# Cross attention with a feed-forward layer: the second maxima tile behind the fourth score tile in two of eight steps

### What does this kernel compute?

```python
# B, N, C = 2, 512, 512; L = 1024 context rows; 16 heads of 32
q = _w8a8_linear(x, wq, bq).reshape(B, N, H, D).transpose(0, 2, 1, 3)   # x: layer-normed
k = (cond @ wk.T + bk).reshape(B, L, H, D).transpose(0, 2, 1, 3)
v = (cond @ wv.T + bv).reshape(B, L, H, D).transpose(0, 2, 1, 3)
scores = jnp.einsum('bhnd,bhld->bhnl', q, k) * inv_sqrt_d + mask[:, None]
attn = jax.nn.softmax(scores, axis=-1)
o = jnp.einsum('bhnl,bhld->bhnd', attn, v)
o = o.transpose(0, 2, 1, 3).reshape(B, N, C)
x = x + _w8a8_linear(o, wo, bo)
x = x + ffn(layernorm(x))          # gate, silu, up, down; hidden size 1408
```

### What was edited?

In steps 3 and 5 of every group that still has maxima tiles to make, the second maxima tile is issued behind the fourth score tile; the weighted values follow as before. Ring places, banks and the order on the other engines stay as they are.

```diff
         SUM_LC = 2
         TURN_LC = 4
+        LATE = (SUM_LC + 1, TURN_LC + 1)
         HOLD = 1
...
                             scores(g, lc, (0,))
                             next_unit()
                             scores(g, lc, (1, 2))
-                            if not with_sums:
+                            if not with_sums and lc not in LATE:
                                 next_unit()
                             scores(g, lc, (3,))
+                            if lc in LATE:
+                                next_unit()
                             if quad(g, lc) >= 1:
                                 weighted_values(*divmod(quad(g, lc) - 1, LC))
```

### Where does the old version spend its time?

One profiled execution on the slowest core, in us unless ns is written; L12 is line 12 of the kernel. 1 busy time (PEld: TensorE's weight loads), 2 busy tenths in 40 slices (PEclk: granted clock), 3 DMA queues, 4 the chain that ended last, 5 costly groups with the idle time before them and its releaser, 6 DMA issues.

```text
span 477.6 us, 6950 instructions
## 1 busy us (share of the span) xinstructions
PE 467.3 (98%) x2390; PEld 302.3 (63%) x2390; DVE 364.4 (76%) x486; ACT 263.1 (55%) x465; POOL 238.2 (50%) x131
## 2 busy tenths in 40 slices
PE   8999899999999999999999999999999999999996
PEld 5888588677555454545544454534478778888884
DVE  3689887997988788978879898789967468483325
ACT  4486986221677576666757796667824223222220
POOL 3004211903489888787978878797022122222320
PEclk9999999999999999999999999999999999999999
DMA  5999997998768937090642800040244424436412
GB/s 188 308 340 406 366 278 251 301 282 320 154 182 183 281 80 164 3 217 26 143 101 61 183 2 1 1 132 2 67 150 137 134 85 151 154 142 218 137 63 91
DMA packets 44389, 77.41 MB, mean 162 GB/s; under 512 B 5280, under 2 KB 13504, under 8 KB 44352
## 3 DMA queue, kind: packets, MB, share of 16 engines
q1 hardware_dynamic: 44064, 76.41, 54.0%
q10 hardware_dynamic: 288, 0.52, 0.3%
HBM read 57.95 MB, written 18.87 MB: 161 GB/s over the span
## 4 chain that ended last, share of the span: by engine, by line
PE 77%; DVE 13%; DMA 4%; ACT 3%; issue 2%; SPq 0%; DVEq 0%; ACTq 0%
PE ps L880 13%; PE ps L902 13%; PE ps L852 12%; PE ps L777 8%; PE ps L778 8%; PE ps L987 4%; PE ps L988 4%; DVE neg_m L1441 4%; PE ps L801 3%; PE ps L689 2%; PE ps L690 2%; PE ps L691 2%; DMA raw<-in_ctx_t 2%; PE ps L812 2%; DVE kq_lo L1415 1%
## 5 line engine op out<-in xcount | busy, mean ns | idle before, releaser
L1441 DVE TENSOR_REDUCE neg_m<-ps 128x1 f32<-128x1024 f32 x128 | 149.9, 1216 | 25.0 <-PE ps L852 24.8
L1190 ACT ACTIVATE p_t<-ps 128x512 f32<-128x512 f32 x256 | 138.7, 596 | 44.4 <-PE ps L880 40.7
L1774 POOL TENSOR_TENSOR p_sum<-p_sum,p_t 128x1024 f32<-128x1024 f32 x44 | 105.5, 2410 | 3.2 <-ACT p_t L1190 0.7
L880 PE MATMUL ps<-q_st,k_st 97*128 97x512 f32 x256 | 95.3, 424 | 0.9 <-ACT p_t L1190 0.9
L1774 POOL TENSOR_TENSOR p_sum<-p_t 128x1024 f32<-128x1024 f32 x29 | 70.1, 2419 | 31.8 <-ACT p_t L1190 26.8
L852 PE MATMUL ps<-k_st,q_st 96*128 96x512 f32 x256 | 83.9, 409 | 0.9 <-DVE kq_lo L1415 0.2
L880 PEld LDWEIGHTS ps<-q_st,k_st 97*128 97x128 f32 x256 | 47.5, 188 | 49.7 <-ACT p_t L1190 35.7
L777 PE MATMUL ps<-xt_hi,k_st 128*128 128x512 f32 x176 | 68.8, 391 | 0.0
L778 PE MATMUL ps<-xt_lo,k_st 128*128 128x512 f32 x176 | 68.5, 389 | 0.0
L902 PE MATMUL ps<-p_t,v_gr 128*32 128x512 f32 x512 | 68.2, 604 | 0.1
L1718 POOL TENSOR_TENSOR v_st<-v_st,bv_bc 128x512 f32<-128x512 f32 x16 | 20.1, 1283 | 88.4 <-DVE qin L1386 34.6
(11 more groups left out here) (143 smaller groups left out, 664.3 us busy)
## 6 DMA issues: line engine op xcount, KB each, us to landing
k_st<-k_hi_d SPq DMA_DIRECT2D x16, 512.0 KB, 6.8
mask_sb<-in_mask SPq DMA_DIRECT2D x3, 2048.0 KB, 13.0
w_int<-in_w_gate SPq DMA_DIRECT2D x22, 256.0 KB, 2.6
w_int<-in_w_up SPq DMA_DIRECT2D x22, 256.0 KB, 3.0
w_int<-in_w_down SPq DMA_DIRECT2D x22, 256.0 KB, 3.6
k_hi_d<-kq_hi SPq DMA_DIRECT2D x16, 256.0 KB, 7.2
k_lo_d<-kq_lo SPq DMA_DIRECT2D x16, 256.0 KB, 8.5
v_d<-v_st SPq DMA_DIRECT2D x16, 256.0 KB, 10.6
```

What stands on the lines that cost most here:

```text
L880: mm = pe.matmul(ps[:, bank, :], k_st[g % SLOTS][0:rows, j, P * lc:P * lc + P], q_st[g % SLOTS][0:rows, j, :], start=True, stop=not with_mask)
L1190: act.activation(p_t[:, q % 4, j, :], ps[:, score_bank(q, j), :], ACT.Exp).then_inc(exp_done, 1)
L1441: dve.tensor_reduce(neg_m[:, g % 2, nt, j:j + 1], ps[:, bank:bank + 2, :], AX_XY, ALU.max, negate=True).then_inc(max_read, 1)
L1774: pool.tensor_tensor(total, former, p_t[:, q % 4, hs, :], ALU.add).then_inc(added_pool, 1)
```

### How long did it take before?

| | |
|---|---|
| time, median of 3 runs | 479.26 us (478.56 to 479.57) |
| profiled execution, its own time | 479.51 us |
| its span in the profile | 477.6 us |
| TensorE matmul busy | 467.3 us (98%) |
| VectorE busy | 364.4 us (76%) |
| ScalarE busy | 263.1 us (55%) |
| GpSimd busy | 238.2 us (50%) |
| granted TensorE clock, mean | 0.999 of full speed |

### What was expected?

The prediction took TensorE to set the pace, with a stall to win in the thirteen reordered steps. Its terms, -1.2 - 0.25 + 0.3 = -1.15 us, gave 478.1 us, range 477.3 to 479.0.

### Did it help?

The kernel needs nearly the same time, 0.36% less.

| | before | after |
|---|---|---|
| time, median of 22 runs | 478.77 us | 477.13 us |
| span of the profiled execution | 477.6 us | 476.0 us |
| its own time | 479.51 us | 477.79 us |

The ratio is 0.9964, with a 95% interval of 0.9953 to 0.9975: the change makes the kernel faster by 1.2 to 2.3 us, and the medians differ by 1.64 us.

A forecast was written before the change was run, and what follows sets the result against it.

The forecast's parts named there:

- Step 3, behind the sums: Behind the sums: in a 0.45 us stall the fourth score tile wins 0.23 us; six groups, about 1.2 us.
- Step 5, behind the turned output: Behind the turned output: hole about 0.3 us, only about 0.05 us a time remains, 0.25 us over five groups.
- Group 0: Without sums or turned output, its two steps lose about 0.15 us each, waiting for the first exp.

### Why the prediction missed

Forecast was 478.1 us (477.3 to 479.0), a gain of 1.15 us; measured were 477.13 us and a gain of 1.64 us (1.63 us in the trace of the attention). The direction and the main mechanism were right, the size too small, and the time fell below the range. Of the distance of 0.97 us, 0.49 us is the kernel before itself: its median was 479.26 us in the 3 runs that the forecast started from, and 478.77 us in all 22 runs, these three among them; no term of the sum stands for that. From 478.77 us the same sum would have given 477.62 us. The other 0.48 us are terms of the sum.

**The main cause.** In each step TensorE makes four score tiles and, for the row maxima of the next group, two maxima tiles. TensorE set the pace, and in two steps of a group it waited for the two PSUM banks of the second maxima tile: behind the sums for VectorE's reduction, behind the turned output for VectorE's reading of it. The fourth score tile was ready earlier and needed neither; put ahead, it is computed within the wait. Each half was run alone: with the new order behind the sums alone the attention took 1.35 us less (ratio 0.9980, 0.9966 to 0.9993), behind the turned output alone 0.44 us less (ratio 0.9988, 0.9973 to 1.0004, the whole time by itself not clear of none), together 1.63 us.

**Step 3, behind the sums: forecast -1.2 us, measured -1.11 us.** Right but for one group. The forecast was that the fourth score tile fits into the wait in six groups, in one of them less well, and that nothing takes its 0.23 us back. Four groups won just that. Group 5 won 0.09 us, because ScalarE puts a scaling of the output (0.80 us) ahead of the first exp and the fourth score tile's load is held up by 0.85 - 0.47 = 0.38 us, two loads taking 0.47 us where nothing waits; from the timeline of the changed kernel:

```profile
269.54 0.80 ACT L1214 ACTIVATE o_sb<-o_sb,rounds,qin 128x512 f32<-128x512 f32 x1
...
270.03 0.42 PEld L881 LDWEIGHTS ps<-q_st,k_st 97*128 97x128 f32 x2
...
270.88 0.19 PEld L881 LDWEIGHTS ps<-q_st,k_st 97*128 97x128 f32 x1 [0.42 <-ACT p_t L1193]
```

Group 6, which the forecast counted in full, won 0.08 us; with this half alone it won 0.24 us, and the other half alone cost it 0.16 us. There the sums wait for VectorE's copy of the quantized output, turned for the output projection, and that copy stands behind an addition of VectorE; counted from the start of the span, the addition started 1.21 us earlier than before but took 2.63 us in place of 2.46 us, since GpSimd's addition beside it had come forward by only 1.04 us. The copy (line 1545; its tile shares the name `mask_sb`) and the sums' load behind it, in the changed kernel:

```profile
295.18 0.74 DVE L1545 TENSOR_SCALAR mask_sb<-ps 128x512 bf16<-128x512 bf16 x2
...
295.99 0.19 PEld L802 LDWEIGHTS ps<-p_sum,ones 128*32 128x32 f32 x8 [1.41 <-DVE mask_sb L1545]
```

**Step 5, behind the turned output: forecast 0.05 us a group, measured 0.15 to 0.17 us in five groups.** This is the step that failed. The forecast had the hole right (it put 0.15 us on it) and then took nearly all of it off, since the first maxima tile of the next step waits for a reduction tied to the turned output's own chain. That load did come late, by 0.09 us, but no matmul was late by it. The gain was handed back in the main only in step 7 of group 4 (+0.19 us), where VectorE has the maxima of the output to make as well: there its work came forward by 0.97 us, TensorE's by 1.15 us. Net -0.61 us in place of -0.25 us.

**Group 0: forecast +0.15 us in each of two steps, measured +0.01 us.** This term failed too. The forecast was that without a hole to fill each step lengthens by the fourth score tile's wait for the first exp. The wait is there: the fourth score tile's load in the changed kernel, step 3 of group 0, from the timeline:

```profile
132.01 0.43 PEld L881 LDWEIGHTS ps<-q_st,k_st 97*128 97x128 f32 x2
...
132.62 0.19 PEld L881 LDWEIGHTS ps<-q_st,k_st 97*128 97x128 f32 x1 [0.18 <-ACT p_t L1193]
132.73 0.43 PEld L853 LDWEIGHTS ps<-k_st,q_st 96*128 96x128 f32 x2
```

It comes 0.61 us behind the first of the two loads before it, 0.14 us later than an undisturbed load; the step still took 3.08 us, against 3.07 us.

Both wrong terms have one root: the forecast took a held-up load for a stalled TensorE. Loads run up to 0.23 us ahead of their matmuls, and the first part of a hold only uses up that lead. The table takes the changed kernel; a kernel with the second maxima tile behind the fourth score tile in every step but the one with the sums ("late order in all steps"); and the kernel before with the fourth score tile made to wait for a later exp of its step:

| hold of a load | growth of its step | where |
|---|---|---|
| 0.14 us | 0.00 to 0.02 us | changed kernel, group 0; late order in all steps, ordinary steps |
| 0.23 us | 0.10 us | late order in all steps, step 1 |
| 0.37 us | 0.25 us | late order in all steps, step 6; waiting for the second exp |
| 0.86 us | 0.73 us | waiting for the third exp |

Growth is the hold less 0.12 to 0.14 us; in one step with a longer hold (0.65 us, late order, step 6 of group 5) it was 0.48 us, 0.17 us less. The rule also sizes the hole of step 5: before, the load of the second maxima tile (222.53) came 0.76 us behind the first of two loads, a hold of 0.29 us, so 0.15 to 0.17 us of stall; 0.15 to 0.17 us were won. From the timeline of the kernel before, group 3:

```profile
221.77 0.43 PEld L880 LDWEIGHTS ps<-q_st,k_st 97*128 97x128 f32 x2
```

In step 3 the 0.45 us that the forecast called a stall is such a hold too; the stall was then about 0.32 us, still more than the 0.23 us of one score tile, so the slip did no harm there.

The Trainium skill, in TensorE: Matmul & The Clock Gate, section "Architectural detail: the array is 16× 32×32, not 1× 128×128", says that the engine's queue can pull weight loads ahead of matmuls in flight. By that rule a short wait of a load need cost nothing, and the runs agree: a hold of 0.14 us cost at most 0.02 us, one of 0.86 us cost 0.73 us.

### What carries over to other kernels?

Where an in-order engine waits for a buffer in the middle of a step, look for work of the same step that is ready already and put it ahead of the wait; it wins at most its own length, and only where there is such a hole. Done in every step but the one with the sums, the same reordering kept 0.24 us in place of 1.63 us, because the tile moved ahead then met waits of its own (up to 0.48 us in a step). Count a held-up weight load by how far its matmul moves, not by the idle time in front of the load, and check whether the engine that releases the buffers has extra work in some groups: there the gain is handed back.

### What did the runs show of the hardware?

- Of a weight load's hold 0.12 to 0.14 us was free ahead of 512-column matmuls at 0.23 us each, at a granted clock of 1.00 (the upper level, 2.4 GHz); a full matmul's lead, 0.23 us, was not: a hold of 0.23 us cost 0.10 us.
- VectorE's addition of two 128x1024 float32 tiles in SBUF made next to no progress while GpSimd's addition of the same shape ran. In group 3 and in group 6 of the kernel before, then in group 6 of the changed kernel, from the timelines:

```profile
223.11 2.37 POOL L1774 TENSOR_TENSOR p_sum<-p_t 128x1024 f32<-128x1024 f32 x1 [1.65 <-ACT p_t L1190]
...
224.66 1.91 DVE L1595 TENSOR_TENSOR p_sum<-p_sum,p_t 128x1024 f32<-128x1024 f32 x1
...
292.83 2.38 POOL L1774 TENSOR_TENSOR p_sum<-p_t 128x1024 f32<-128x1024 f32 x1
...
293.83 2.46 DVE L1595 TENSOR_TENSOR p_sum<-p_sum,p_t 128x1024 f32<-128x1024 f32 x1
```

```profile
291.79 2.38 POOL L1777 TENSOR_TENSOR p_sum<-p_t 128x1024 f32<-128x1024 f32 x1
...
292.62 2.63 DVE L1598 TENSOR_TENSOR p_sum<-p_sum,p_t 128x1024 f32<-128x1024 f32 x1
```

From VectorE's start to GpSimd's end it is 0.82, 1.38 and 1.55 us, and VectorE takes 1.91, 2.46 and 2.63 us: each time that overlap and 1.08 or 1.09 us more. With no addition of GpSimd beside it (eight times from 334 us on in the kernel before) it takes 1.22 us, so only some 0.13 us of it passed within the overlap. In group 6 VectorE's addition came forward by 1.21 us and GpSimd's by 1.04 us; the difference of 0.17 us is the part of the gain that was lost there. The Trainium skill, SBUF — State Buffer, section "Terms", calls the port pair that the two engines share an exclusive lock, held for a whole instruction; the three rows agree with it.
